# TensorE's steady chunks as a hardware loop over two chunks, with its head on a fetch block's border

## The edit

TensorE executes chunk 0 as written out code, chunks 1 to 24 as a loop of 12 passes over two chunks each, and chunks 25 to 27 as written out code again. In the loop the chunk's number is a register expression, so waits take their values from registers. Waits that another wait implies are left out: both on `h_done` in layer 2 and the one on `v_done[0]` in layer 3, in most units. The wait on `wT_done` moves a few lines up, and a semaphore increment `power_free` is added behind the wait on `squares_done`. Ahead of the matmuls that keep the clock up in the transition, the code is padded to slot 128 of a block of 256 instructions (`addr_align`; the padding is branched over). The other engines' code is unchanged.

```diff
+        power_free = sem("power_free")
...
+        LOOPED = (RP - 1 - 2) // 2 * 2
+        LOOP_SLOT = 128
...
                 def layer2(k, u, ab, first, left):
-                    if ab == 0:
+                    if ab == 0 and (first or not left):
                         for i in range(2):
                             pe.wait_ge(h_done[i], unit + 1)
                     pe.wait_ge(v_done[ab], unit + 1)
-                    if ab == 0 and u == 0 and k:
+                    if ab == 0 and u == 0 and not first:
                         pe.wait_ge(g_done, k + 1)
...
-                def layer3(k, u, d):
+                def layer3(k, u, d, follows=True):
                     if d == 0:
-                        for ab in range(2):
-                            pe.wait_ge(v_done[ab], unit + 2)
-                        if k == 0 and u == 0:
+                        if not follows:
+                            pe.wait_ge(v_done[0], unit + 2)
+                        pe.wait_ge(v_done[1], unit + 2)
+                        if isinstance(k, int) and k == 0 and u == 0:
                             pe.wait_ge(g_done, 1)
...
                         for p in range(STEPS):
                             pe.wait_ge(squares_done, STEPS * q + p + 1)
+                            pe.sem_inc(power_free, 1)
...
                         if at is STEADY:
                             pe.wait_ge(v_done[0], UNITS * (q - 1) + UNITS - 1 + 2)
                             bank = Y
+                            pe.wait_ge(wT_done, q + 1)
                         pe.sem_inc(wb_free, 1)
...
-                        pe.wait_ge(wT_done, q + 1)
+                            pe.wait_ge(wT_done, q + 1)
...
+                pe.addr_align(256, offset=LOOP_SLOT, max_nops=0)
                 keep_warm(12)
...
-                body_of_chunks(chunk)
+                chunk(0, 0, True, 2)
+                with pe.Fori(0, LOOPED // 2) as r:
+                    chunk(2 * r + 1, 1, False, 2)
+                    chunk(2 * r + 2, 0, False, 2)
+                for k in range(LOOPED + 1, RP):
+                    chunk(k, k % 2, False, min(RP - 1 - k, 2))
```

More of the change, by code:

```diff
@@ L739, in chunk @@
                         for d in range(2):
-                            layer3(k, UNITS - 1, d)
+                            layer3(k, UNITS - 1, d, False)
                 def first_deviations():
```

## The computation

```python
# convolution branch: y = clip(batchnorm(conv3x3(sign(layernorm_c(x)), sign(w) * 2^n)), -1, 1)
x = x + _L0_conv_ref(_ln_c(x), L0_conv_weight, L0_conv_gamma, L0_conv_beta)
t = _to_tokens(x)                       # (B, H*W, C)
t = t + _L0_ffn_ref(_ln_t(t), ...)      # as below, on n = layernorm(t)
x = _from_tokens(t, x)

def _L0_ffn_ref(n, Wr, br, W1, b1, ...):
    feat = jnp.mean(n, axis=0)                           # over the batch
    w = softmax(feat @ Wr + br)                          # 8 gates for each position
    h = relu(_bn(einsum('bfd,edh->bfeh', n, W1) + b1))   # layer 1 of each expert
    h = relu(_bn(einsum('bfeh,ehk->bfek', h, W2) + b2))  # layer 2
    y = einsum('bfeh,ehd->bfed', h, Wo) + bo             # layer 3
    return einsum('bfed,fe->bfd', y, w)
```

## Baseline

| | before |
|---|---|
| device time, median of 3 (lowest to highest) | 1305.86 us (1303.9 to 1306.3) |
| profiled execution, its own time | 1303.65 us |
| its span in the trace | 1301.7 us, 36,324 instructions |
| TensorE matmuls | 1261.6 us busy, 97% of the span, 14,628 |
| VectorE | 848.4 us, 65% |
| ScalarE | 821.3 us, 63% |
| GpSimd | 663.2 us, 51% |
| chain that ended last | PE 93%, issue 3%, DVE, POOL, ACT 1% each |
| instruction queues | q8: 103 packets, 1.69 MB; q14: 41 packets, 0.34 MB |
| mean granted TensorE clock | 0.994 |

### Its profile

How to read it: one execution, slowest core, us unless ns; L and a number is a source line. 1 busy time by engine, 2 the same in 40 slices (tenths; PEclk the granted TensorE clock), 3 DMA queues, 4 the chain that set the end, 5 groups by cost and what they waited for, 6 DMA issues and landing times.

```text
span 1301.7 us, 36324 instructions
## 1 busy us (share of the span) xinstructions
PE 1261.6 (97%) x14628; PEld 627.8 (48%) x14628; DVE 848.4 (65%) x1495; ACT 821.3 (63%) x1046; POOL 663.2 (51%) x607
## 2 busy tenths in 40 slices
PE   6999989999999999999999999999999999999997
PEld 4678744454454444444445444444444444544453
DVE  4444656677677676666776676766676766776654
ACT  5677756666566666566666666666666666666543
POOL 0051514645665645556456656556656456655462
PEclk9999989999999999999999999999999999999999
DMA  9798502332333333333323433323433323333211
GB/s 214 191 196 200 108 16 62 83 87 56 74 87 79 86 76 63 79 76 83 87 63 73 90 73 87 87 63 68 94 73 86 81 57 79 83 84 86 57 40 29
DMA packets 262768, 112.50 MB, mean 86 GB/s; under 512 B 243336, under 2 KB 247008, under 8 KB 262624
## 3 DMA queue, kind: packets, MB, share of 16 engines
q1 hardware_dynamic: 261360, 108.87, 37.8%
q0 software_dynamic: 1264, 1.61, 0.6%
HBM read 84.25 MB, written 26.17 MB: 85 GB/s over the span
## 4 chain that ended last, share of the span: by engine, by line
PE 93%; issue 3%; DVE 1%; POOL 1%; ACT 1%; DMA 0%; SPq 0%; POOLq 0%; DVEq 0%
PE ps L656 26%; PE ps L617 26%; PE ps L639 25%; PE ps L554 8%; PE ps L539 3%; PE ps L672 2%; PE ps L677 2%; POOL sums L492 0%; POOL o L496 0%; POOL o L486 0%; DVE xin L1035 0%; PE ps L592 0%; DMA out<-o 0%; PE ps L688 0%; DMA gb<-in_L_conv_gamma 0%
## 5 line engine op out<-in xcount | busy, mean ns | idle before, releaser
L1019 DVE SCALAR_TENSOR_TENSOR v<-ps,negb,wb 128x448 f32<-128x448 f32 x896 | 572.9, 678 | 325.2 <-PE ps L639 321.2
L831 ACT ACTIVATE h<-ps,bias 128x896 f32<-128x896 f32 x448 | 449.9, 1004 | 304.7 <-PE ps L617 302.1
L656 PE MATMUL ps<-v,wo 64*64 64x448 f32 x3584 | 458.1, 541 | 3.6 <-issue 3.2
L617 PE MATMUL ps<-xn,w 64*64 64x448 f32 x3584 | 454.9, 540 | 6.9 <-issue 6.5
L639 PE MATMUL ps<-h,w 64*64 64x448 f32 x3584 | 456.3, 538 | 4.3 <-issue 3.9
L492 POOL TENSOR_TENSOR sums<-sums 128x448 f32<-128x448 f32 x112 | 127.6, 1139 | 310.3 <-ACT sums L837 310.3
L639 PEld LDWEIGHTS ps<-h,w 64*64 64x64 f32 x3584 | 178.7, 133 | 173.2 <-issue 148.1
L656 PEld LDWEIGHTS ps<-v,wo 64*64 64x64 f32 x3584 | 158.0, 132 | 177.5 <-issue 160.9
L617 PEld LDWEIGHTS ps<-xn,w 64*64 64x64 f32 x3584 | 149.2, 131 | 188.9 <-issue 184.9
L486 POOL TENSOR_TENSOR o<-xin,gconst 128x448 f32<-128x448 f32 x112 | 125.9, 1138 | 173.9 <-DMA out<-o 108.2
L496 POOL TENSOR_TENSOR o<-o,sums 128x448 f32<-128x448 f32 x112 | 130.6, 1166 | 8.8
(11 more groups left out here) (167 smaller groups left out, 553.2 us busy)
## 6 DMA issues: line engine op xcount, KB each, us to landing
xa<-in_x SPq DMA_DIRECT2D x128, 196.0 KB, 5.1
xin<-in_x SPq DMA_DIRECT2D x224, 112.0 KB, 2.9
out<-o SPq DMA_DIRECT2D x224, 112.0 KB, 2.5
spread<-rs_rows SPq DMA_DIRECT2D x108, 224.0 KB, 4.1
wb<-gate_rows SPq DMA_DIRECT2D x54, 112.0 KB, 2.8
rs_rows<-rs SPq DMA_DIRECT2D x54, 7.0 KB
gate_rows<-wT SPq DMA_DIRECT2D x54, 1.8 KB
rows<-in_L_ffn_g POOLq DMA_DIRECT2D x2, 256.0 KB, 4.9
```

The source lines that it names most:

```text
L617: last = mm(ps[64 * two:64 * two + 64, L1_BANKS + ab, 0:NG], w1[half, P * q + C * two:P * q + C * two + C], xn[half, s, g, :], start=True, ...
L656: last = mm(ps[64 * par:64 * par + 64, ACC_BANKS + low, 0:NG], wo[rows_, 2 * Q + d, :], v[rows_, u % 2, par, d, :], start=(Q == 0 and d == ...
L831: A(h[:, u % 2, i], ps[:, L1_BANKS:L1_BANKS + 2, 0:NG], ACT.Relu, bias=bias[:, 0, q:q + 1]).then_inc(h_done[i], 1)
L1019: last = V.scalar_tensor_tensor(out=v[:, u % 2, ab, d, :].rearrange("p (b w) -> p b w", w=W), in0=ps[:, L2_BANKS[ab] + d, 0:NG].rearrange( ...
```

## A guess before measuring

TensorE was taken to set the time from 205 to 1255 us, its only idle time being "issue" gaps. 1305.9 - 8.7 saved + 1.5 given back = 1298.7; predicted 1299 us, between 1294 and 1320.

## Measured

The kernel now needs 1.3% less time.

With TensorE's loop the kernel took 1286.0 us (median; 1285.2 to 1288.0), before it 1305.7 us; the ratio is 0.987, 95% interval 0.984 to 0.989. The profiled executions took 1303.65 us before, 2 us under the median, and 1288.0 us after, the slowest of four and 2 us over the median. So the traces show some 4 us less gain than the medians.

A forecast was written before the change was run, and what follows sets the result against it.

The forecast's parts named there:

- "Issue" gaps are late blocks: TensorE, 205 to 1255 us: 10.5 us idle in 13 gaps that no semaphore holds, read as instruction blocks arriving late.
- The saving, 8.7 us: TensorE's loop: passes 2 to 12 fetch nothing, so 22 of 26.6 chunks lose their gaps, 10.5 x 22 / 26.6.
- What is given back, 1 to 2 us: Before and in the loop's first pass: the branch over the padding and that pass cost 1 to 2 us.
- The body stays resident: TensorE's two-chunk loop body, estimated at 7 to 7.5 blocks, stays within eight blocks of instruction memory.
- The way to slower: Fetching ahead overwrites the loop's head; 11 back-edges each stall 1.4 to 2.65 us, gaps stay: 15 to 29 us more; chance 0.27.
- Register arithmetic hides behind queued matmuls: In TensorE's loop, the waits' arithmetic hides behind queued matmuls, as in the convolution loop; no time added.
- The left-out waits bring nothing: TensorE, 205 to 1255 us: no semaphore holds the idle time, so leaving waits out saves nothing.

## Looking back

### Why the forecast had the cause right and the size wrong

**The main cause of the result.** TensorE no longer fetches its instructions in passes 2 to 12 of its loop (chunks 3 to 24), and the pauses that those fetches caused are gone. Fetches fell from 103 to 29, and the 24 looped chunks from 947.7 to 922.5 us. The first pass of the loop, with the same instructions and seven fetches, took 1.9 us longer than each later one; eleven times that is 21 us of the 25.2 us. With a loop body of four chunks, whose blocks are fetched anew in every pass, there were 111 fetches, and the kernel took 1309.5 us against 1300.6 us of before on that chip: the loop form brings nothing on balance. It isn't without effect, since the fetches of that loop cost 14.0 us away from its closing branches, against 27.4 us before; but five closing branches that had to fetch their target cost 20.7 us. With the left-out waits put back in the two-chunk loop the kernel took 0.988 of before, as the change does (0.987): leaving the waits out brings nothing.

**"Issue" gaps are late blocks: right.** The forecast read 10.5 us of idle time with no releaser as waits for instruction blocks. Each of the nine pauses of over 1 us between starts of matmuls before ends 2.3 to 2.8 us after a fetch began, and in the looped chunks of after 0.2 us of such gaps is left.

**The saving, 8.7 us: wrong, and this is the step that failed.** The forecast took the idle time in the profile for the whole cost of the fetches and scaled 10.5 us by 22 of 26.6 chunks. The 24 looped chunks took 25.2 us less. Matmuls overlap (0.54 us long, one burst of four every 0.376 us), so short pauses leave no idle time and long ones show less than they cost: a pause of 1.83 us showed as 1.29 us. Timed by units (eighths of a chunk) against passes that fetch nothing, the delay before was 27.4 us, 8.2 us of it in 32 units that were late by less than 0.5 us. The forecast had 39.5 us for a chunk in hand; the fewest that a chunk of before took is 38.2 us. Multiplying that difference by 22 chunks would have given about 28 us.

**What is given back, 1 to 2 us: too small, and in another place.** It was expected at the padding and in the loop's first pass. Neither gave anything back: in spite of the padding the loop's first chunk began at 223.2 us instead of 223.7 us, and the first pass took 78.6 us where the same two chunks had taken 79.6 us. What was lost lies behind the loop, where written-out chunks fetch again: chunk 26 took 49.1 us instead of 38.7 us, with a pause of 4.0 us, near whose end 6.8 us at 1.2 GHz began. These chunks are written out with the waits left out, the form that took 42.9 us a chunk when all chunks had it; no run has the loop with the waits kept behind it. With the waits put back inside the loop alone, the clock held behind it and the two chunks there cost 4.8 us more than before. In the profiled spans 25.2 us saved, less 10.3 us behind the loop, and 0.6 us gained elsewhere, is the measured 15.5 us. The medians differ by 19.7 us; how much their executions lost behind the loop isn't recorded.

**The body stays resident: right, and by little.** The estimate was 7 to 7.5 blocks; it is 1,774 instructions, 6.9 blocks of 256. The Trainium skill (Runtime: NRT & Kernel Launch, Instruction fetch mechanics) gives TensorE 2048 instructions; the trace agrees in so far as a loop body of 1,798 instructions was kept and one of 3,542 was not. It wasn't enough for a body of 1,774 instructions whose head lay half a block further on, so that it touched eight blocks: every second branch back missed. The same section says that a taken branch whose target isn't in the current two pages must fetch it; that doesn't hold here, since branches back over seven blocks took 0.2 us and fetched nothing.

**The way to slower: real, but not met.** The forecast gave 0.27 to the head being displaced by fetching ahead, at 1.4 to 2.65 us for each of 11 back-edges. With the head moved by half a block it happened, at every second back-edge: a single block was fetched 1.5 to 2.0 us before the closing branch, the branch took 3.3 to 4.4 us, and the kernel 1.010 of before. The forecast had too many such branches (5 of 11 missed) and each too cheap: the units at a miss were late by 4.2 us. Its range, up to 1320 us, left out its own slower case, 1321 to 1335 us.

**Register arithmetic hides behind queued matmuls: right.** A chunk of the loop that fetches nothing takes 38.3 us with it; the quickest chunk of before, with constants, took 38.2 us.

**The left-out waits bring nothing: right in the loop, not outside.** Put back inside the loop, the waits changed nothing (0.988 against 0.987 of before). With all chunks written out and the waits left out the kernel took 7% more (1392.8 against 1300.6 us), with as many fetches as before; ten increments that nothing reads, in each chunk, in their place gave 1309.4 us. Why the additional instructions help stays open.

### What to carry to other kernels

On an engine whose records overlap, as TensorE's do here, idle time is a lower bound: compare the mean period of a repeated stage with its quickest instance, and multiply the difference by the count. Where that difference comes with instruction fetches, try a loop whose body the engine's instruction memory holds, count its instructions, and lay its head on a block's border; here a body that wasn't kept, or a head half a block further on, cost more than the loop gained. Look at what follows the loop too, since fetching starts again there (10.3 us lost here).

### What was not expected of the hardware

- A back-edge that misses (a block is fetched before the loop goes on) held the closing branch for 3.3 to 4.4 us instead of 0.2 us. The fetch began 0.9 to 2.0 us after the branch and took 0.9 to 1.4 us; TensorE idled 2.6 us at the first miss of the four-chunk loop.
- A body that reaches 110 instructions into an eighth block missed at every second back-edge, not at all of them: the pass behind a miss fetched eight blocks and hit, and the next one fetched a single block 1.5 to 2.0 us before its closing branch and missed.
- Ten sequencer instructions fewer in a chunk of 876 made written-out code 7% slower, with as many fetches (102 and 103).
- 64 semaphore increments in a row in TensorE's stream followed each other every 0.15 us and left TensorE idle for 9.1 us.
- Pauses of TensorE were followed by half the clock: the one of 4.0 us behind the loop by 6.8 us of it, four of the five missed back-edges of the four-chunk loop by 3.4 us each. The nine pauses of 1 to 2 us in the middle of the kernel before were not, and neither was one of 3.6 us behind the loop in the run with the waits put back inside it.
